# Value and output weights of self-attention multiplied in advance, narrow maxima sharing a bank, and a new order of loads

## The diff under test

The value third of W_qkv is multiplied with W_out at the start (W_v W_out, through a transpose of W_v), and so is the value bias, which joins b_out. The transposes, copies and products with W_out at the end of each self-attention tile are left out, and `add` scales and adds the weighted sum itself. In cross-attention the units of up to 256 keys of two or four heads are put side by side into one bank and reduced by one instruction. The rest of the first queries and the first two expert loads are issued after the first row of maxima instead of ahead of it.

```diff
+def max_units(c):
+    units = []
+    for i in range(TPC * c, TPC * (c + 1)):
+        keys = min(P * (i + 1), S_CTX)
+        parts = [(k, min(CH, keys - k)) for k in range(0, keys, CH)]
+        units += [(i, (h,), k, w) for h in range(GH) for k, w in parts if 2 * w > CH]
+        for k, w in parts:
+            if 2 * w <= CH:
+                each = min(GH, CH // w)
+                units += [(i, tuple(range(h, h + each)), k, w) for h in range(0, GH, each)]
+    return units
...
@@ qkv_phase, vector
+                        v.tensor_copy(bv[:], m.b_qk[:, 2 * KC:3 * KC, None].to_broadcast([P, KC, P])).then_inc(s_bv, 1)
+                    if c == 2:
+                        v.wait_ge(s_wvh, 1)
+                        v.tensor_tensor(whl[:, 1, :, 2 * D:], p_v[:, KC:2 * KC, :], whl[:, 0, :, 2 * D:],
+                                        ALU.subtract).then_inc(s_wvl, 1)
+                        v.wait_ge(s_bo, 1)
+                        v.tensor_tensor(m.b_rows[:], p_v[:, 0, :], m.b_rows[:], ALU.add).then_inc(s_br, 1)
@@ qkv_phase, gpsimd
-                g.wait_ge(m.s_w, 16 * m.EARLY)
+                g.wait_ge(s_br, 1)
@@ qkv_phase, scalar
-                a.copy(whl[:, 0], m.w_qkv[:]).then_inc(s_wh, 1)
+                a.copy(whl[:, 0, :, 0:2 * D], m.w_qkv[:, :, 0:2 * D]).then_inc(s_wh, 1)
+                a.wait_ge(s_wt, 1)
+                a.copy(wvT[:], p_v[:, 0:KC, :]).then_inc(s_wT, 1)
                 copy_xnT(0)
+                a.wait_ge(s_wv, 1)
+                a.copy(whl[:, 0, :, 2 * D:], p_v[:, KC:2 * KC, :]).then_inc(s_wvh, 1)
@@ qkv_phase, tensor
+                def value_weights():
+                    pe.wait_ge(s_wT, 1)
+                    for o in range(KC):
+                        for k in range(KC):
+                            last = pe.matmul(p_v[:, KC + o, :], wvT[:, k, o * P:(o + 1) * P], m.w_out[:, k, :],
+                                             start=(k == 0), stop=(k == KC - 1))
+                    last.then_inc(s_wv, 1)
+                    pe.wait_ge(s_bv, 1)
+                    for k in range(KC):
+                        last = pe.matmul(p_v[:, 0, :], bv[:, k, :], m.w_out[:, k, :],
+                                         start=(k == 0), stop=(k == KC - 1))
+                    last.then_inc(s_bo, 1)
...
+                pe.wait_ge(m.s_w, 16 * m.EARLY)
+                for k in range(KC):
+                    for o in range(KC):
+                        last = pe.transpose(p_v[:, k, o * P:(o + 1) * P],
+                                            m.w_qkv[:, o, 2 * D + k * P:2 * D + (k + 1) * P], m.ident[:])
+                last.then_inc(s_wt, 1)
                 transposes(0)
+                value_weights()
                 pe.wait_ge(s_wl, 1)
...
@@ self_attention_phase, tensor
-                    context_T(i - 2)
                     weigh(i - 1)
-                    project(i - 2)
...
@@ self_attention_phase, vector
-                def normalise(i):
+                def add(i):
+                    xs = m.x_res[:, ds(i * D, D)]
                     v.wait_ge(s_pv, NC + i * NC + NC)
-                    v.wait_ge(s_ct, i + 1)
-                    v.scalar_tensor_tensor(out=ctx_n[:], in0=p_o[:], scalar=rsum[:], in1=m.b_rows[:, 0:D],
-                                           op0=ALU.mult, op1=ALU.add).then_inc(s_ctx, 1)
+                    v.scalar_tensor_tensor(out=xs, in0=p_o[:], scalar=rsum[:], in1=xs,
+                                           op0=ALU.mult, op1=ALU.add).then_inc(s_add, 1)
...
-                def add(i):
-                    v.wait_ge(s_y, 1 + i + 1)
-                    xs = m.x_res[:, ds(i * D, D)]
-                    v.tensor_tensor(xs, p_y[:, 1, :], xs, ALU.add).then_inc(s_add, 1)
...
@@ self_attention_phase, scalar
                     copy_pT(i - 1, 0)
-                    copy_ctxT(i - 2)
                     mixed(i)
...
@@ cross_attention_phase, tensor, unit
-                    last = pe.matmul(bank[:, 0:w], qs[0:STACK, g % 2, h * T + i * P:h * T + (i + 1) * P],
-                                     ks[0:STACK, g % 2, h * KT + k0:h * KT + k0 + w], start=True, stop=not diag)
...
+                    for n, h in enumerate(heads):
+                        last = pe.matmul(bank[:, n * w:(n + 1) * w], qs[0:STACK, g % 2, h * T + i * P:h * T + (i + 1) * P],
+                                         ks[0:STACK, g % 2, h * KT + k0:h * KT + k0 + w], start=True, stop=not diag)
...
@@ cross_attention_phase, vector
-                        v.reduce_max(mx_part[:, h * TPC + i % TPC, k0 // CH:k0 // CH + 1], bank[:, 0:w],
-                                     AX_X).then_inc(s_taken, 1)
+                        first, nh = heads[0] * TPC + i % TPC, len(heads)
+                        v.reduce_max(mx_part[:, first:first + (nh - 1) * TPC + 1:TPC, k0 // CH],
+                                     bank[:, 0:nh * w].rearrange("p (h w) -> p h w", w=w), AX_X).then_inc(s_taken, 1)
@@ cross_attention_phase, sync
-                query_stack(sp, m, 0, T // 2, T, m.s_tail)
-                load_half(0)
-                load_half(1)
...
                     if what == "rows":
                         rows(n)
+                        if n == 0:
+                            query_stack(sp, m, 0, T // 2, T, m.s_tail)
+                            load_half(0)
+                            load_half(1)
@@ build
-                    sp.dma_start(b_qk[:], b_qkv[0:2 * D].rearrange("(m p) -> p m", p=P),
+                    sp.dma_start(b_qk[:], b_qkv.rearrange("(m p) -> p m", p=P),
                                  allow_slow_non_contiguous=True).then_inc(m.s_w, 16)
-                    sp.dma_start(w_out[:], W_out.rearrange("(k p) n -> p k n", p=P)).then_inc(m.s_later, 16)
+                    sp.dma_start(w_out[:], W_out.rearrange("(k p) n -> p k n", p=P)).then_inc(m.s_w, 16)
...
```

More of the change, by code:

```diff
@@ L59 @@
 AHEAD = 4
-UNITS = [[(i, h, k, min(CH, min(P * (i + 1), S_CTX) - k)) for i in range(TPC * c, TPC * (c + 1)) for h in range(GH)
-          for k in range(0, min(P * (i + 1), S_CTX), CH)] for c in range(NC)]
+def max_units(c):
[9 more added lines that the diff above has]
+    return units
+UNITS = [max_units(c) for c in range(NC)]
 def cross_schedule():
@@ L77, in vector_work @@
     def vector_work(x):
-        return UNITS[CHUNKS[x[1]][1]][x[2]][3] + 64 if x[0] == "unit" else 600
+        if x[0] != "unit":
+            return 600
+        _, heads, _, w = UNITS[CHUNKS[x[1]][1]][x[2]]
+        return len(heads) * w + 64
     total = sum(vector_work(x) for x in stream)
@@ L142, in qkv_phase @@
         whl = m.sb("w_qkv_hl", [P, 2, KC, 3 * D], BF16, st)
+        wvT = m.sb("w_v_T", [P, KC, D], F32, st)
+        bv = m.sb("b_v_cols", [P, KC, P], F32, st)
         p_t = m.pb("p_t", [P, KC, CH], F32, st)
@@ L150, in qkv_phase @@
         s_mm, s_hi, s_lo = m.sem("projected", st), m.sem("high_ready", st), m.sem("low_ready", st)
+        s_wt, s_wT, s_bv = m.sem("w_v_transposed", st), m.sem("w_v_T_ready", st), m.sem("b_v_spread", st)
+        s_wv, s_wvh, s_wvl = m.sem("w_v_out", st), m.sem("w_v_high", st), m.sem("w_v_low", st)
+        s_bo, s_br = m.sem("bias_out", st), m.sem("bias_rows", st)
         NOUT = 2 * KC + 1
@@ L192, in _ @@
                         v.wait_ge(s_wh, 1)
-                        v.tensor_tensor(whl[:, 1], m.w_qkv[:], whl[:, 0], ALU.subtract).then_inc(s_wl, 1)
+                        v.tensor_tensor(whl[:, 1, :, 0:2 * D], m.w_qkv[:, :, 0:2 * D], whl[:, 0, :, 0:2 * D],
+                                        ALU.subtract).then_inc(s_wl, 1)
                         low_xnT(0)
+                    if c == 0:
+                        v.wait_ge(m.s_w, 16 * m.EARLY)
+                        v.tensor_copy(bv[:], m.b_qk[:, 2 * KC:3 * KC, None].to_broadcast([P, KC, P])).then_inc(s_bv, 1)
[5 more added lines that the diff above has]
+                        v.tensor_tensor(m.b_rows[:], p_v[:, 0, :], m.b_rows[:], ALU.add).then_inc(s_br, 1)
                 rows(NC - 1)
-                v.wait_ge(m.s_w, 16 * m.EARLY)
                 for c in range(NC):
@@ L208, in _ @@
                     g.wait_ge(s_xn, (c + 1) * TPC)
-                    g.tensor_tensor(xs, xs, m.b_rows[:, None, D:2 * D].to_broadcast([P, TPC, D]), ALU.add
+                    g.tensor_tensor(xs, xs, m.b_rows[:, None, :].to_broadcast([P, TPC, D]), ALU.add
                                     ).then_inc(s_bias, 1)
@@ L261, in _ @@
                         pe.wait_ge(s_lo, c * NOUT)
+                    else:
+                        pe.wait_ge(s_wvl, 1)
+                        pe.wait_ge(s_br, 1)
                     for j in range(TPC):
@@ L275, in self_attention_phase @@
         ppT = m.sb("ppT", [P, NC, 2, TPC * P], BF16, st)
-        ctx_n = m.sb("ctx_n", [P, D], F32, st)
-        ctxT = m.sb("ctxT", [P, KC, P], F32, st)
         mx4 = m.sb("mx4", [P, NC], F32, st)
@@ L287, in self_attention_phase @@
         p_o = m.pb("p_o", [P, D], F32, st)
-        p_y = m.pb("p_y", [P, 2, D], F32, st)
```

(58 more changed lines are left out.)

## The computation

```python
def attn(x, W_qkv, b_qkv, W_out, b_out):          # x = layernorm(x), D = 256
    qkv = x @ W_qkv + b_qkv
    q, k, v = jnp.split(qkv, 3, axis=-1)
    scores = jnp.einsum('bqd,bkd->bqk', q, k) / 16.0
    ctx = jnp.einsum('bqk,bkd->bqd', softmax(scores), v)
    return ctx @ W_out + b_out

def xattn(query, key, value, Wq, Wk, Wv, Wo):      # 16 heads of 16, causal
    q, k, v = heads(query @ Wq.T), heads(key @ Wk.T), heads(value @ Wv.T)
    scores = where(tril, q @ k.T / 4.0, -1e9)
    return merge(softmax(scores) @ v) @ Wo.T

x = x + attn(layernorm(x), ...)
x = x + xattn(layernorm(x), ctx, ctx, ...)
x = x + ffn(layernorm(x), ...)
```

## The kernel as it stood

| quantity | value |
|---|---|
| time, median of 3 runs | 1172.39 us (1172.36 to 1172.45) |
| profiled execution, its own time | 1177.69 us |
| its span in the profile | 1175.9 us |
| busy in the span: PE, DVE, ACT, POOL | 92%, 67%, 43%, 22% |
| PE busy from 120 to 200 us (self-attention) | 79.68 of 80.00 us, granted clock 1.00 |
| PE, DVE, ACT busy from 600 to 700 us (cross-attention) | 98.59, 86.98, 65.67 of 100.00 us |
| PE, DVE busy from 370 to 380 us (its first maxima) | 10.00, 10.00 of 10.00 us, granted clock 0.50 |
| PE, DVE busy from 20 to 40 us (projections) | 11.42, 19.22 of 20.00 us |

### One profiled run, no edit

How to read it: one execution, slowest core, us unless ns; L and a number is a source line. 1 busy time by engine, 2 the same in 40 slices (tenths; PEclk the granted TensorE clock), 3 DMA queues, 4 the chain that set the end, 5 groups by cost and what they waited for, 6 DMA issues and landing times. The chain is left out here.

```text
span 1175.9 us, 24995 instructions
## 1 busy us (share of the span) xinstructions
PE 1078.0 (92%) x9238; PEld 680.9 (58%) x9258; DVE 791.4 (67%) x1684; ACT 504.9 (43%) x702; POOL 257.0 (22%) x192
## 2 busy tenths in 40 slices
PE   3789999998967999999999999998899999999993
PEld 1547677776632323333333333226898899999993
DVE  5656666664768888888888888704765555555565
ACT  1345455554420456666666666682312222222220
POOL 2200000000400242234425223402364000000046
PEclk9899999999985799999999999998799999999997
DMA  6040000000177724491854442011382767676635
GB/s 208 1 158 18 0 0 0 0 0 1 54 156 175 99 73 141 148 132 39 288 69 102 144 145 72 24 50 72 147 316 93 255 225 233 239 240 224 227 92 153
DMA packets 63261, 141.47 MB, mean 120 GB/s; under 512 B 7453, under 2 KB 46686, under 8 KB 54750
## 3 DMA queue, kind: packets, MB, share of 16 engines
q1 hardware_dynamic: 60126, 132.22, 37.8%
q0 software_dynamic: 3072, 8.39, 2.2%
HBM read 97.99 MB, written 42.60 MB: 120 GB/s over the span
## 5 line engine op out<-in xcount | busy, mean ns | idle before, releaser
L860 DVE TENSOR_REDUCE mx_part<-p_ring 128x1 f32<-128x512 f32 (+4 forms) x640 | 334.0, 578 | 51.3 <-PE p_ring L763 32.5
L818 ACT ACTIVATE pw<-p_st 128x1024 f32<-128x1024 f32 (+4 forms) x296 | 258.2, 919 | 167.6 <-PE p_st L734 166.7
L763 PE MATMUL p_ring<-ks,qs 96*128 96x512 bf16 (+4 forms) x640 | 202.1, 357 | 20.8 <-DMA qs<-q_parts 12.6
L763 PEld LDWEIGHTS p_ring<-ks,qs 96*128 96x128 bf16 x640 | 59.1, 98 | 189.5 <-DVE mx_part L860 139.8
L734 PE MATMUL p_st<-qs,ks 98*128 98x512 bf16 (+4 forms) x592 | 159.2, 356 | 1.8 <-ACT pw L818 1.1
L751 PE MATMUL p_acc<-pw,vg 128*32 128x512 f32 (+4 forms) x1184 | 143.0, 555 | 2.6 <-POOL pw L846 2.0
L1466 ACT ACTIVATE h<-p_h 128x512 f32<-128x512 f32 x90 | 53.8, 597 | 200.1 <-PE p_h L1062 200.1
L1062 PE MATMUL p_h<-xT,w_up 128*128 128x128 bf16 x1872 | 111.0, 219 | 1.1 <-DMA w_up<-w_img 0.8
L1062 PEld LDWEIGHTS p_h<-xT,w_up 128*128 128x128 bf16 x1872 | 106.4, 98 | 4.2 <-issue 1.9
L1075 PE MATMUL p_y<-w_sb,xhl 128*128 x936 | 108.7, 273 | 0.0
L454 ACT COPY ppT<-p_pt 128x1024 bf16<-128x1024 bf16 x64 | 64.8, 1013 | 88.2 <-PE p_pt L319 84.1
(11 more groups left out here) (159 smaller groups left out, 1348.0 us busy)
## 6 DMA issues: line engine op xcount, KB each, us to landing
w_up<-w_img SPq DMA_DIRECT2D x39, 1024.0 KB, 5.2
w_img<-w_shared SPq DMA_DIRECT2D x18, 1024.0 KB, 5.0
xhl<-in_L_ffn_routed_up SPq DMA_DIRECT2D x8, 1024.0 KB, 7.7
xhl<-in_L_ffn_routed_down SPq DMA_DIRECT2D x8, 1024.0 KB, 8.6
w_sb<-w_img SPq DMA_DIRECT2D x8, 1024.0 KB, 13.2
xb<-x_slots SPq DMA_DIRECT2D x45, 128.0 KB, 4.9
x_slots<-zeros SPq DMA_DIRECT2D x39, 128.0 KB, 1.8
ks<-k_parts SPq DMA_DIRECT2D x24, 208.0 KB, 7.4
```

Of the source, the lines that this page charges most:

```text
L763: last = pe.matmul(bank[:, 0:w], qs[0:STACK, g % 2, h * T + i * P:h * T + (i + 1) * P], ks[0:STACK, g % 2, h * KT + k0:h * KT + k0 + w], s ...
L818: a.activation(pw[0:keys[j], n % PRING, 2 * pair:2 * pair + 2, off:CH], p_st[0:keys[j], pair, :, off:CH], ACT.Exp, scale=1.0 / 4.0).then_i ...
L860: v.reduce_max(mx_part[:, h * TPC + i % TPC, k0 // CH:k0 // CH + 1], bank[:, 0:w], AX_X).then_inc(s_taken, 1)
```

## Measured

The kernel now needs 2.3% less time.

The changed kernel takes 1146.36 us (median of 4 runs, 1144.99 to 1148.43) where the kernel before takes 1172.42 us (1172.36 to 1176.49 in that comparison). The ratio is 0.9771, with a 95% interval of 0.9745 to 0.9797: about 26 us, 2.3%, faster. The time lies in the predicted range, 2 us above its centre, but two of the terms behind the centre were off in opposite directions.

What follows compares the result with a forecast made beforehand. TensorE was taken as the bound, busy 79.68 of 80 us in self-attention and 98.6% of cross-attention. The terms 25 + 6 - 3 = 28 us less gave 1144 us, range 1135 to 1154 us.

Steps and rivals of the forecast that it cites:

- Self-attention, forecast 25 us: Self-attention: 3.4 us off the last tile's chain, 21 us off the other tiles, part of 2.5 us idle; about 25 us less.
- Projections, forecast 3 us more: Projections: new weight products take 3 us on TensorE, VectorE gets two waits and some 1.5 us of work; 3 us added.
- the first transposes at the half clock: Start of the projections: the new products take more than 3 us at the half clock, where eight transposes took 1.97 us.
- Cross-attention, forecast 6 us: Cross-attention: TensorE is busy 98.6% and its products stay; only the first stretch and scattered ring stalls give about 6 us.
- 108 reductions at 0.15 us: Cross-attention: 108 of VectorE's 640 maxima vanish at about 0.15 us each, so VectorE loses 16 us of work.
- Order of loads, forecast nothing: Loads around the first maxima: their rows come sooner, but no wait on them shows in the trace; 0 us.

## Afterwards

### Why the prediction was right in sum and wrong in two of its terms

The change makes the kernel 26 us faster, 1172.4 to 1146.4 us, and the forecast was 28 us. In the profiled executions it is 29.5 us: 19.1 us less in self-attention, 16.1 us less from there to the end of cross-attention, 0.9 us more in the projections and 4.9 us more behind it all. That the time came out 2 us from the forecast is luck in part: self-attention gave 5.9 us less than forecast and the part behind cross-attention lost 4.9 us, while cross-attention gave 10.1 us more and the projections lost 2.1 us less. The two causes were run apart. With the multiplied weights alone the kernel took 1157.8 us against 1175.8 us, with narrow heads sharing banks alone 1161.2 us, and with the new order of loads alone 1172.4 us, which can't be told from no change.

**Self-attention, forecast 25 us, measured 19.1 us.** The mechanism was right: TensorE bounds the stage, and with the transpose of the context and the product with W_out gone from its stream a tile went from 13.33 to 12.25 us, and the last chain from 3.84 to 0.48 us. The term that was mis-sized is the busy time of the removed rows, 22.8 us for 16 tiles, taken as a whole and with idle time added. A group of products ends, in its row, about 0.16 us after the next group has started: the four products with W_out show 1.03 us but the next group follows after 0.87 us, and the two transposes show 0.41 us and free TensorE after 0.25 us. That is 1.12 us per tile by starts against 1.43 us by busy time, and 1.08 us was gained; the idle time in front of the removed instructions gave nothing that shows. The Trainium skill has such an overlap in "TensorE: Matmul & The Clock Gate", section "Step-by-step: what each phase is for": the drain of one product overlaps the fill of the next. This trace agrees: a record of the product with W_out lasts 381 ns on average, and four of them take 0.87 us from start to next start, 0.22 us each.

**Projections, forecast 3 us more, measured 0.9 us more.** The multiplication of the weights was to delay every chunk by its time on TensorE. It takes 3.8 us there, but it fills the 2.45 us in which TensorE had waited for the low part of the first chunk, and the first projection starts only 0.55 us later and then takes 5.34 us instead of 7.57 us for its 24 products. VectorE does hold the second chunk back, as forecast, but by 0.6 us more, not 3 us. The forecast also put the first transposes at the half clock because eight of them took 1.97 us; the granted clock reads 1.00 there, so no row shows that reason.

**Cross-attention, forecast 6 us, measured 16 us.** This is the step that failed: "TensorE is busy 98.6% of this stage and its products stay", so little could be gained. The share is no bound. A product's record ends up to 0.16 us after the next one could have started, so a wait shorter than that leaves no gap to be seen: a score product of 65 columns took 196 ns of busy time with one head to a bank and takes 79 ns with four, with records of the same length. From 500 to 700 us TensorE did 1336 products before and 1377 after, at 98.6 and 99.98% busy. A better reading was in the row of its weight loads, which waited 139.8 us for VectorE to free a bank. The Trainium skill warns of this in "Perfetto Trace Analysis", section "Identifying the Most-Contended Engine": the busy share of matmuls is no good measure of headroom, and that of the weight loads is one of two to judge it by. Here the weight loads' share rose from 35.9 to 37.1% between 500 and 700 us, 3.3% more, as the products did, which agrees.

What pays is not the cost of a reduction either. 108 reductions at 0.15 us would have been 16 us, near what was measured, and it would have been the wrong reason: with the narrow heads side by side in one bank but a reduction for each, so that VectorE had its 640 instructions again, the kernel took 1145.3 us, as fast as with the grouped ones. With one head to a bank in the new order it took 1164.9 us, and the gain was gone. The main cause of cross-attention's gain is that 532 banks instead of 640 pass between TensorE and VectorE; from the start of the cross projections to the last output of cross-attention these two kernels, with the same 640 reductions each, differ by 17.8 us, 0.16 us for each bank. Measured against the old order of the units, without shared banks, the gain is 13.9 us, 0.13 us for each. Whether a bank costs this by its two waits, or because three banks of 65 columns give VectorE too little to do while TensorE spends 1.06 us on a step's value products, the runs don't separate.

**Order of loads, forecast nothing, measured nothing that can be told from noise.** The first row of maxima goes through DRAM in 1.4 us instead of 8.1 us, and the first exponential waits for TensorE's maxima in either case. The new order alone had a ratio of 0.9988 (0.9963 to 1.0012), which leaves room for up to 4 us.

**Given back behind cross-attention, not foreseen: 4.9 us in the profiled execution.** TensorE waits 5.0 us for the scattered rows of the routed experts, where it had waited 1.25 us, and goes on at a granted clock of 0.54 for some 5 us. This stretch and the rest vary from run to run: from the last output of cross-attention to the end it takes 374.3 to 380.9 us in the eight traces, and both ends belong to kernels with the shared banks. So it isn't shown to be an effect of the change.

### What to carry to other kernels

What a TensorE instruction costs is the distance from its start to the next one's start, not its busy time: the short groups here carried a tail of some 0.16 us that their successor hid. A busy share near 100% on TensorE does not say that it is the bound when it shares a small ring of banks with another engine: count its products per window, and read what its weight loads wait for. In such a ring, fill every bank: each of the 108 banks saved here was worth 0.13 to 0.16 us, whether for its waits or for what a bank holds; and split the instruction count from the bank count in an experiment before crediting either.

### What the runs showed of the hardware

- Narrow reductions overlap when they follow each other without a wait between them. In the kernel with one reduction per head in a shared bank (groups by line and shape, 400 to 700 us), the reductions of 65 columns are 215 ns long each but take 8.0/52 = 154 ns of busy time, and those of 256 and 128 columns overlap likewise, 353 and 219 ns each. These three lie on one line of 1.04 ns a column and some 86 ns fixed:

```profile
L878 DVE TENSOR_REDUCE mx_part<-p_ring 128x1 f32<-128x256 f32 x36 | 12.7, 415 | 0.0
L878 DVE TENSOR_REDUCE mx_part<-p_ring 128x1 f32<-128x65 f32 x52 | 8.0, 215 | 1.0 <-PE p_ring L783 1.0
L878 DVE TENSOR_REDUCE mx_part<-p_ring 128x1 f32<-128x128 f32 x36 | 7.9, 278 | 1.9 <-PE p_ring L783 1.6
```

- With one head to a bank, in the same order, the 65-column reductions take 8.5/48 = 177 ns of busy time each. The lengths of single records in the kernel before, 218 ns for 65 columns and 685 ns for 512, give 0.150 us as the fixed part of a reduction. A merged one saves less: over all maxima 8.5/108 = 0.08 us, near the 86 ns of the line above.
- TensorE's records of score products with 65 columns last 193 to 196 ns either way, but take 196 ns of busy time each with one head to a bank and 79 ns with four heads side by side.
- The same self-attention takes 221.4 us in the trace of the kernel before and 219.7 us in that of the kernel with only the loads moved. The first has a dip of the granted clock to 0.77 and 0.88 between 75 and 85 us, and the second none.
- The kernel before itself varies between 1171.4 and 1178.7 us over 13 runs on one chip, more than the 0.01% spread of its first three runs suggested.
